# Where the up projection and the rows turned back stand in TensorE's order of a graph-attention and quantised feed-forward kernel

**Profiler page.** The page is one execution under the profiler, slowest core; times in us unless marked ns, Lnnn a source line. Parts: engine busy times, 40 slices in busy tenths (PEclk is TensorE's granted clock), DMA queues, the critical chain, the costliest instruction groups (busy, mean ns, idle before and its releaser), DMA issues.

```text
span 721.9 us, 12023 instructions
## 1 busy us (share of the span) xinstructions
PE 605.0 (84%) x3238; PEld 436.3 (60%) x3238; DVE 587.2 (81%) x1500; ACT 471.5 (65%) x1003; POOL 507.8 (70%) x605
## 2 busy tenths in 40 slices
PE   2599999999999899899889988996689998989620
PEld 1486776776767667667667766684445555555410
DVE  5645898887999987997988999869879888889761
ACT  0326586785876965956867868858456676676640
POOL 7256777787788877787787888676557767767531
PEclk9999998998999989989989999989579999999755
DMA  3722222132132332231221322153213333241101
GB/s 115 224 60 74 73 74 74 59 104 73 60 103 74 111 94 62 87 114 59 90 86 59 103 73 70 61 153 117 68 59 118 104 110 117 92 140 58 59 29 51
DMA packets 27047, 63.32 MB, mean 88 GB/s; under 512 B 6589, under 2 KB 11845, under 8 KB 26958
## 3 DMA queue, kind: packets, MB, share of 16 engines
q0 software_dynamic: 16640, 51.96, 22.8%
q1 hardware_dynamic: 10358, 10.84, 4.9%
HBM read 37.02 MB, written 21.01 MB: 80 GB/s over the span
## 4 chain that ended last, share of the span: by engine, by line
PE 48%; ACT 15%; issue 14%; POOL 10%; DVE 10%; DMA 0%; ACTq 0%; DVEq 0%; POOLq 0%
PE bank L1107 20%; PE bank L1147 9%; PE bank L1030 5%; PE bank L1012 4%; ACT sb L627 3%; POOL out_dram L865 3%; ACT sb L718 2%; ACT sb L635 2%; DVE sb L430 2%; ACT sb L723 2%; PE bank L1138 2%; PE bank L1039 2%; ACT sb L642 2%; POOL sb L856 2%; PE bank L1125 1%
## 5 line engine op out<-in xcount | busy, mean ns | idle before, releaser
L1107 PE MATMUL bank<-sb 128*128 128x256 f32 x640 | 156.9, 402 | 2.1 <-ACT sb L723 1.9
L1107 PEld LDWEIGHTS bank<-sb 128*128 128x128 f32 x640 | 126.6, 203 | 22.9 <-ACT sb L723 4.2
L856 POOL DMA_INDIRECT sb<-in_x_dram,sb x80 | 86.6, 1083 | 28.4 <-issue 28.0
L865 POOL DMA_INDIRECT out_dram<-sb x80 | 82.7, 1033 | 32.7 <-issue 28.3
L829 POOL TENSOR_TENSOR sb<-sb 128x1024 f32<-128x1024 f32 x40 | 94.5, 2362 | 6.9 <-DVE sb L376 6.8
L834 POOL TENSOR_TENSOR sb<-sb 128x6 f32<-128x6 f32 x41 | 57.2, 1395 | 48.7 <-DVE sb L402 48.4
L1030 PE MATMUL bank<-sb 128*96 128x256 f32 x320 | 83.8, 408 | 0.7 <-issue 0.7
L635 ACT ACTIVATE sb<-sb 128x512 int16<-128x512 f32 x80 | 60.6, 805 | 34.0 <-POOL sb L841 33.6
L665 ACT ACTIVATE sb<-bank,sb 128x256 f32<-128x256 f32 x160 | 76.5, 556 | 7.1 <-PE bank L1012 7.1
L430 DVE SCALAR_TENSOR_TENSOR sb<-bank,sb 128x512 f32<-128x512 f32 x80 | 56.0, 739 | 24.4 <-PE bank L1039 24.4
L1125 PE MATMUL bank<-sb 128*128 128x256 f32 x320 | 73.9, 384 | 0.0
(11 more groups left out here) (189 smaller groups left out, 1229.4 us busy)
## 6 DMA issues: line engine op xcount, KB each, us to landing
sb<-sb SPq DMA_DIRECT2D x10, 512.0 KB, 3.2
sb<-in_x_dram,sb POOLq DMA_INDIRECT x120, 3.6
out_dram<-sb POOLq DMA_INDIRECT x80, 2.9
sb<-in_L_gnn_Wk_dram SPq DMA_DIRECT2D x1, 1024.0 KB, 5.4
sb<-in_L_gnn_Wq_dram SPq DMA_DIRECT2D x1, 1024.0 KB, 5.3
sb<-in_L_gnn_Wv_dram SPq DMA_DIRECT2D x1, 1024.0 KB, 5.3
sb<-in_L_gnn_Wo_dram SPq DMA_DIRECT2D x1, 1024.0 KB, 6.1
sb<-in_dst_dram SPq DMA_DIRECT2D x1, 390.6 KB
```

Source lines behind the costliest of these rows:

```text
L856: G.indirect_dma_start(xin[par][:, j, :], None, x[:, :], bass.IndirectOffsetOnAxis(ap=rows_i[:, 2 * u + j:2 * u + j + 1], axis=0)).then_in ...
L865: G.indirect_dma_start(out[:, :], bass.IndirectOffsetOnAxis(ap=sct_i[:, 2 * u + j:2 * u + j + 1], axis=0), res[par][:, j, :], None, bounds ...
L1107: last = T.matmul(EB[m % 2][:, side * ROWS:(side + 1) * ROWS], w[:, k, m * P:(m + 1) * P], hT[:, side, k, :], start=(k == 0), stop=(k == K ...
```

**Timings so far.**

- time, median of three: 718.71 us
- the profiled execution: its own time, its span: 723.63 us, 721.9 us
- TensorE busy, matmuls: 605.0 us (84%)
- TensorE busy, weight loads: 436.3 us (60%)
- VectorE busy: 587.2 us (81%)
- ScalarE busy: 471.5 us (65%)
- GpSimd busy: 507.8 us (70%)
- chain that ended last, by engine: TensorE 48%, ScalarE 15%, issue 14%, GpSimd 10%, VectorE 10%
- granted TensorE clock, 308 to 312, 316 to 320, 320 to 324, 324 to 328 us: 1.00, 0.60, 0.54, 1.00
- the same, 364 to 368, 368 to 372, 372 to 376, 376 to 380 us: 1.00, 0.50, 0.64, 1.00

**Computes.**

```python
def _L0_gnn_ref(h, ...):                       # n = 10000 nodes, width 512, 2500 edges sorted by dst
    q, k, v = (h @ Wq), (h @ Wk), (h @ Wv)     # each reshaped to (n, 8, 64)
    e = jnp.einsum('ehd,ehd->eh', k[src], q[dst]) / np.sqrt(DK)
    attn = segment_softmax(e, dst)             # written out with segment_max and segment_sum
    a = jax.ops.segment_sum(attn[:, :, None] * v[src], dst, num_segments=n).reshape(n, DM)
    o = a @ Wo
    x = _layernorm(h + o, ln1_g, ln1_b)
    f = jax.nn.relu(x @ W1 + b1) @ W2 + b2     # 512 -> 32 -> 512
    return _layernorm(x + f, ln2_g, ln2_b)

def _L0_ffn_ref(x, w_up, w_down):
    h = _bitlinear(x, w_up)                    # rows quantised to 8 bits, weights to -1, 0, 1
    h = jax.nn.relu(h)
    h = _ste_round_clamp_int8(h)
    return _bitlinear(h, w_down)

x = x + _L0_gnn_ref(_layernorm(x), ...)
x = x + _L0_ffn_ref(_layernorm(x)[None], ...)[0]
```

**Patch.** In the edge steps the first half of the output projection is cut: its pieces 0 and 1 stay between the transposes of xq and the up projection, and pieces 2 and 3 go behind the up projection, ahead of rows turned back. In every third step of the message stage and in the plain steps at the end, the rows are turned back ahead of the up projection. The first two steps of each block keep their order.

```diff
--- before.py
+++ after.py
@@ -1059,7 +1059,7 @@
             def min_unit(u):
                 return min(u, UNITS - 1) if isinstance(u, int) else u
 
-            def step(q, par, scores=None, gaps={}):
+            def step(q, par, scores=None, back_first=True, gaps={}):
                 live = live_at(q, par)
                 gap = lambda name: gaps.get(name, nothing)()
                 run = lambda n, stage, *a: stage(*back(q, par, n), *a) if live(n) else None
@@ -1067,9 +1067,12 @@
                 gap("z")
                 run(3, transpose_xq)
                 gap("xqT")
+                if back_first:
+                    run(1, rows_back, live(4))
                 run(3, up)
                 gap("up")
-                run(1, rows_back, live(4))
+                if not back_first:
+                    run(1, rows_back, live(4))
                 run(1, ffn)
                 gap("f")
                 run(0, transpose_x, live(3))
@@ -1138,29 +1141,32 @@
                 T.matmul(EB[m % 2][:], headexp[:, m, :], ab[:].rearrange("h s r -> h (s r)"), start=True,
                          stop=True).then_inc(bc_pe, 1)
 
-            def edge_output(h, par, j):
+            def edge_output(h, par, j, c0, c1):
                 k = num(h, par)
-                if j == 0:
+                if j == 0 and c0 == 0:
                     pe.wait_ge(aC_s[par], 16 * h + 16)
-                at_least(pe, y_s, 2 * (k - 1) + 1 + j)
-                for c in range(KC):
+                if c0 == 0:
+                    at_least(pe, y_s, 2 * (k - 1) + 1 + j)
+                for c in range(c0, c1):
                     last = T.matmul(EB[j][:], aC[par][:, c, j * P:(j + 1) * P], wo_sb[:, c, :], start=(c == 0),
                                     stop=(c == KC - 1))
-                last.then_inc(o_pe, 1)
+                if c1 == KC:
+                    last.then_inc(o_pe, 1)
 
             def output_gaps(h, par):
-                return {"xqT": lambda: edge_output(h, par, 0), "xT": lambda: edge_output(h, par, 1)}
+                return {"xqT": lambda: edge_output(h, par, 0, 0, 2), "up": lambda: edge_output(h, par, 0, 2, KC),
+                        "xT": lambda: edge_output(h, par, 1, 0, KC)}
 
             def m_body(h, r, last=False):
                 i = 2 * h + r
                 now = lambda f, *a: nothing if last else lambda: f(i, *a)
                 before = lambda f, *a: lambda: f(i - 1, *a)
                 seq = lambda *fs: lambda: [f() for f in fs]
-                step(*m_step(h, r, 0), gaps={"xqT": before(edge_v, 0), "xT": before(edge_scores, *m_step(h, r, 0)),
+                step(*m_step(h, r, 0), back_first=False, gaps={"xqT": before(edge_v, 0), "xT": before(edge_scores, *m_step(h, r, 0)),
                                              "q2T": before(edge_v, 1)})
                 if isinstance(i, int) and i == 1:
                     weights_done()
-                step(*m_step(h, r, 1), scores=i - 1, gaps={
+                step(*m_step(h, r, 1), scores=i - 1, back_first=False, gaps={
                     "z": seq(now(edge_transpose, 0), now(edge_transpose, 1)),
                     "xqT": seq(now(edge_transpose, 2), now(edge_transpose, 3)),
                     "xT": now(edge_qk, 0, False), "q2T": now(edge_qk, 1, False),
@@ -1189,11 +1195,11 @@
             for t in range(NSTEP0, NODE_UNITS - 1):
                 step(*divmod(t, 2))
             NH = NODE_UNITS // 2
-            step(NH - 1, 1, gaps=dict(output_gaps(0, 0), z=lambda: pe.wait_ge(wo_in, 16)))
+            step(NH - 1, 1, back_first=False, gaps=dict(output_gaps(0, 0), z=lambda: pe.wait_ge(wo_in, 16)))
             with pe.Fori(0, F_ITERS) as i:
                 for par in range(2):
-                    step(NH + i, par, gaps=output_gaps(i + par, 1 - par))
-            step(NH + F_ITERS, 0, gaps=output_gaps(F_ITERS, 1))
+                    step(NH + i, par, back_first=False, gaps=output_gaps(i + par, 1 - par))
+            step(NH + F_ITERS, 0, back_first=False, gaps=output_gaps(F_ITERS, 1))
             for t in range(UNITS - 1, UNITS + 3):
                 step(*divmod(t, 2))
```

**After the run.** Faster: a run takes 1.1% less time than it did.

The kernel after the change took 709.09 us (median of five, 707.25 to 711.94), the kernel before 718.2 us beside it (716.43 to 719.27). The medians lie 9.1 us apart. The ratio over all executions, which is not that of the medians, is 0.9886, with a 95% interval of 0.9853 to 0.9919: 8 us less, 6 to 11 by the interval.

What follows compares the result with a forecast made beforehand. It took TensorE as the busy engine in the edge steps, and VectorE's unbroken run as what holds the third steps. Gains of 4.5 + 0.5 + 0.3 make 5.3 us, giving 713.6 us; range 708.5 to 718.0 us.

Steps and rivals of the forecast that it cites:

- term for the edge steps: Edge steps: two output pieces behind the up projection remove TensorE's wait before the transposes of x; 4.5 us less.
- the whole wait before the transposes of x: Edge steps: TensorE's wait for the normalising L627 goes entirely, 6.8 us over ten steps.
- a weight load or two: Edge steps: the cut leaves a weight load or two bare, besides 0.15 to 0.2 us a step before the projection.
- VectorE busy 12.7 us of an edge step: Edge steps: VectorE, busy 12.7 of 13.9 us, has room for the change.
- second step: Third message steps: filling TensorE's 1.23 us idle with rows turned back only moves it behind the projection; 0 to 0.1 us each.
- 0.5 us in all for these steps: Third steps of the message stage: 0 to 0.1 us gained a step, 0.5 us in all.
- a thing that could go either way: Third steps: clock halves in seven or so, 2 to 3 us each; moved idle may make that rarer or more frequent.
- 0.3 us for the last steps: Last two steps with rows to turn back: may give another 0.3 us.

**Why the prediction was right or wrong.**

The forecast was 713.6 us, from a sum of 5.3 us less (718.71 less 5.3 is 713.4), in a range of 708.5 to 718.0. Measured were 709.09 us against 718.2, so the direction and the range held, and the size was 3 to 4 us too small.

The main cause is the edge steps, as forecast. ScalarE normalised the new rows only behind the relu on the up projection, and the projection stood behind a whole output half. With two of the four pieces put behind the projection, ten edge steps went from 136.29 to 130.03 us, and with that part of the change alone the kernel took 712.47 us against 718.91 (ratio 0.9919, 0.9887 to 0.9952). With TensorE's order untouched and only ScalarE's relu put behind the normalising, the ten steps took 128.39 us: the held-up normalising is the cause, and the cut is one of two ways to free it.

The forecast's term for the edge steps, 4.5 us, was mis-sized; the traces give 6.26 us in ten steps. It took off the whole wait before the transposes of x, 6.8 us in ten steps, and put back 0.15 to 0.2 us a step for TensorE's wait before the projection, and a weight load or two without a size. Without these loads 4.8 to 5.3 us would be left, so they must fill the gap to 4.5.

Nine of those waits, 6.1 us, lie in the edge steps; the tenth, 0.69 us, stands ahead of the first step and stayed. But the idle in the row undersizes the wait: from the start of the feed-forward matmul to the start of the transposes it was 1.36 or 1.44 us, with idles of 0.64 to 0.73 us, and became 0.55, so 0.81 to 0.89 us a step were gained. In after the transposes start at 565.98, before the modelled end of the feed-forward matmul at 566.14; behind the wait they could not overlap it so. On the other side the cut cost 0.3 us a step, not 0.15 to 0.2 (4.00 against 3.69 us from the output's first matmul to the rows turned back); with three pieces ahead of the projection it cost 0.09, so most was the projection's wait for its input. The rest of the 0.61 to 0.69 us by which these steps got shorter is some 0.1 us in small differences further on.

The forecast also had VectorE busy 12.7 us of an edge step; the trace of before gives 11.7 of 13.74 and 12.0 of 13.92 us, which leaves it more room and changes nothing in the sum.

The forecast's second step, that an idle filled ahead of the projection in a third step only moves behind it, was right for a block of three steps at full clock: 47.8 us before and 47.8 to 48.0 after, with 12.8 us fewer before the projection over the whole span and 7.3 us more before the two matmuls that wait for VectorE. Its 0.5 us in all for these steps was wrong, because it left the clock at zero. The forecast took the clock as a thing that could go either way.

With the rows moved alone the kernel took 715.84 us against 718.91 (ratio 0.9962, 0.9941 to 0.9984), at a mean clock of 0.936 to 0.943 against 0.927 to 0.934. With the rows turned back both ahead of the projection and in the old place, the same order as before plus a useless copy, it took 710.57 us against 717.83 at 0.953 to 0.955. In the profiled executions the clock fell in five of seven third steps before and in none with the copy. That TensorE's filled idle raises the clock is shown by the copy. For the move alone it is likely, and not shown: its trace has falls in six of seven third steps, three of them shorter ones, and with the edge steps changed alone, where the third steps have the old order, the mean clock was 0.931 to 0.938 and the trace has falls in three of seven.

The 0.3 us for the last steps can't be seen: the part behind the edge steps took 43.4 us before and after, and 43.1 us both with the rows moved alone and with the edge steps changed alone. What is not settled is why the clock falls in one third step and not in another in which TensorE did the same (2.77 us of 4 busy in both).

**What to carry to other kernels.**

When an engine waits for a second one, look what that second one waited for in its own order; a short instruction with a late input (here a relu of 0.46 us) can hold up a ready one, and it may be simpler to swap them there than to cut the first engine's work: here the swap brought ten edge steps to 128.39 us and the cut to 130.03. Size such a wait from start to start, not by the idle time in the row. And an idle that other engines set, so that filling it saves nothing, can still be worth filling on TensorE: here a useless copy of the rows turned back, 1.1 us in each third step, took 7.8 us off together with the move of the rows, which alone took 2.7 off, and the mean granted clock rose from 0.927 to 0.934 before to 0.953 to 0.955. Whether it pays elsewhere is not shown.

**What the runs showed of the hardware.**

Transposes keep the clock up. The copy consists of eight f32 transposes of 128x128 in each third step, and with the rows turned back ahead of the projection and again behind it the mean clock was 0.953 to 0.955, against 0.927 to 0.934 before and 0.936 to 0.943 without the second copy. The Trainium skill, "TensorE: Matmul & The Clock Gate", Part 4: PE-mode transpose, says that full clock doesn't engage for transposes, as they don't count as busy in the same way; in this kernel the measurement says otherwise.

Half clock needed no long stop ahead of it: in the kernel before, the longest idle of TensorE in the third step ahead of the fall at 316 to 320 us (granted clock 0.60) was 1.23 us.

VectorE stood still for GpSimd. In a third step of before at full clock, timeline:

```profile
211.26 2.36 POOL L829 TENSOR_TENSOR sb<-sb 128x1024 f32<-128x1024 f32 x1
...
212.82 0.83 DVE L335 TENSOR_SCALAR sb<-sb 128x2 f32<-128x2 f32 x1
```

And in one of after:

```profile
204.64 2.37 POOL L829 TENSOR_TENSOR sb<-sb 128x1024 f32<-128x1024 f32 x1
...
206.88 0.17 DVE L335 TENSOR_SCALAR sb<-sb 128x2 f32<-128x2 f32 x1
```

A VectorE instruction on two columns took 0.83 us and ended at 213.65, just when GpSimd's addition did (213.62); where the addition was nearly over, it took 0.17. In the kernel before, each of the ten executions of L335 that took 0.30 us or more ended 0.02 to 0.03 us behind such an addition. The Trainium skill, "SBUF — State Buffer", Who interferes with whom, says that a tensor_scalar in a two-port mode and a GpSimd instruction shut each other out, and the trace agrees, though it doesn't show the mode. The length of a third step goes with it: in the seven blocks of all seven kernels, a third step at full clock took 15.68 to 15.76 us where this instruction took 0.17 us, and 16.30 to 16.33 us where it took 0.81 to 0.84. In the kernel with the rows turned back twice, one that met the addition earlier took 1.25 us (at 353.08); its step took 16.82 us, and its block the 49.1 us at a clock of 1.00.

In after the third step shown was 0.62 us shorter than in before (15.69 against 16.31), but the step ahead of it was 0.76 us longer (17.03 against 16.27), and the block stayed as it was. That isn't the moved rows' doing: with the edge steps changed alone the same block has steps of 17.03 and 15.70 us.
